# Eight-core adaLN block: the attention rounds put into another order on TensorE, VectorE and ScalarE

## The diff under test

In a round TensorE's key sums move ahead of the carry and of the second half of the value projection: behind four of its eight steps, where they stood behind six. On VectorE the six small steps of the shares are taken apart, and the two halves of the statistics, their merge and the mean of chunk c-2 are put between them; the gates come first, then the second half of the residual of chunk c-2; the score of chunk c-2 and the first half of the residual of chunk c-1 go to the end of the round. On ScalarE the norm of chunk c+1 goes ahead of the variance's square, which is taken of chunk c-3. The eight semaphores of the modulation's first weights become four, each for two transfers. The declaration lists of the semaphores are left out of the diff.

```diff
@@ -318,7 +318,7 @@
 
 def pool_program(e, T, S):
     for s8 in range(8):
-        e.dma_start(T["wq"][s8], T["wmod"][s8 * 128:(s8 + 1) * 128, 0:2048]).then_inc(S[f"wq{s8}"], 16)
+        e.dma_start(T["wq"][s8], T["wmod"][s8 * 128:(s8 + 1) * 128, 0:2048]).then_inc(S[f"wq{s8 // 2}"], 16)
     e.dma_start(T["idb"], T["c_id"]).then_inc(S["consts_pool"], 16)
     e.dma_start(T["Ub"], T["c_U"]).then_inc(S["consts_pool"], 16)
     e.dma_start(T["ones1b"], T["c_ones1"]).then_inc(S["consts_pool"], 16)
@@ -529,12 +529,12 @@
         exps(c)
         if c in RSTD_AT:
             first_rstd(RSTD_AT[c])
-        if c >= 2:
-            second_var(c - 2)
+        if c + 1 < NCH:
+            normed(c + 1)
+        if c >= 3:
+            second_var(c - 3)
         if c == 20:
             second_rstd(0)
-        if c + 1 < NCH:
-            normed(c + 1)
         if c == 1:
             for half, bank in enumerate(("pX", "pCR")):
                 e.wait_ge(S["ga_mm"], half + 1)
@@ -545,8 +545,9 @@
             turned(c + 1)
         if MOD_AT <= c < MOD_AT + 6:
             mod_copy(c - MOD_AT)
+    second_var(NCH - 3)
+    heads_out(NCH - 1)
     second_var(NCH - 2)
-    heads_out(NCH - 1)
     norm_sq(0)
     second_var(NCH - 1)
     second_rstd(1)
@@ -802,15 +803,21 @@
     arguments(1)
     amplitudes(1)
 
+    def first_half(c, h):
+        if h == 0:
+            e.wait_ge(S["x", c % NXS], 16 * (c // NXS + 1))
+            if c > 0:
+                e.wait_ge(S["ln_mv"], c)
+        e.bn_stats(T["bn"][:, 6 * h:6 * h + 6], xrow(T, c)[:, 512 * h:512 * h + 512]).then_inc(S["bn"], 1)
+
+    def first_merge(c):
+        e.wait_ge(S["bn"], 2 * c + 2)
+        e.bn_aggr(T["mv"][:, 2 * c: 2 * c + 2], T["bn"]).then_inc(S["ln_mv"], 1)
+
     def first_stats(c):
-        xc = xrow(T, c)
-        e.wait_ge(S["x", c % NXS], 16 * (c // NXS + 1))
-        if c > 0:
-            e.wait_ge(S["ln_mv"], c)
-        e.bn_stats(T["bn"][:, 0:6], xc[:, 0:512])
-        e.bn_stats(T["bn"][:, 6:12], xc[:, 512:1024]).then_inc(S["dve"], dve.up())
-        e.wait_ge(S["dve"], dve.n)
-        e.bn_aggr(T["mv"][:, 2 * c: 2 * c + 2], T["bn"]).then_inc(S["ln_mv"], 1)
+        first_half(c, 0)
+        first_half(c, 1)
+        first_merge(c)
 
     def first_shift(g):
         e.wait_ge(S["ln_rs"], g + 1)
@@ -878,11 +885,16 @@
         half_gain(T["h2x"][:, 512:1024])
         e.engine_nop().then_inc(S["gbb"], 1)
 
-    def residual(c):
+    def residual_a(c):
         xc = xrow(T, c)
         e.wait_ge(S["o_a"], c + 1)
+        if c > 0:
+            e.wait_ge(S["mean2"], c)
         e.scalar_tensor_tensor(xc[:, 0:512], T["pX"], 1.0, xc[:, 0:512], ALU.mult, ALU.add,
                                accum_out=T["sm"][:, 0:1]).then_inc(S["xh_a"], 1)
+
+    def residual_b(c):
+        xc = xrow(T, c)
         e.wait_ge(S["o_b"], c + 1)
         e.scalar_tensor_tensor(xc[:, 512:1024], T["pCR"], 1.0, xc[:, 512:1024], ALU.mult, ALU.add,
                                accum_out=T["sm"][:, 1:2]).then_inc(S["xh_b"], 1)
@@ -911,26 +923,33 @@
         e.scalar_tensor_tensor(T["jkD"], xrow(T, c), T["nm"][:, c:c + 1], T["Rb"], ALU.add, ALU.mult,
                                accum_out=T["s_sb"][:, c:c + 1]).then_inc(S["s1"], 1)
 
-    def shares(c):
-        dw = T["dw"]
+    def shares_open(c):
         e.wait_ge(S["dens"], c + 1)
         e.wait_ge(S["den_read"], c + 1)
         now, then = T["run"][:, (c % 2) * 16:(c % 2 + 1) * 16], T["run"][:, ((c + 1) % 2) * 16:((c + 1) % 2 + 1) * 16]
-        e.tensor_tensor(T["dc"], T["pTOT"][:, 64:80], now, ALU.add).then_inc(S["dve"], dve.up())
+        e.tensor_tensor(T["dc"], T["pTOT"][:, 64:80], now, ALU.add).then_inc(S["den_s"], 1)
         e.tensor_tensor(then, T["pTOT"][:, 80:96], now, ALU.add).then_inc(S["den_read"], 1)
+
+    def shares_past(c):
         e.wait_ge(S["dw"], c + 1)
-        e.wait_ge(S["dve"], dve.n)
-        e.tensor_tensor(T["dc"], T["dc"], dw[:, 16:32], ALU.mult).then_inc(S["dve"], dve.up())
-        e.wait_ge(S["dve"], dve.n)
-        e.tensor_tensor(T["dc"], T["dc"], dw[:, 0:16], ALU.add).then_inc(S["dve"], dve.up())
-        e.wait_ge(S["dve"], dve.n)
-        e.reciprocal(T["rd"], T["dc"]).then_inc(S["dve"], dve.up())
-        e.wait_ge(S["dve"], dve.n)
+        e.wait_ge(S["den_s"], 4 * c + 1)
+        e.tensor_tensor(T["dc"], T["dc"], T["dw"][:, 16:32], ALU.mult).then_inc(S["den_s"], 1)
+
+    def shares_own(c):
+        e.wait_ge(S["den_s"], 4 * c + 2)
+        e.tensor_tensor(T["dc"], T["dc"], T["dw"][:, 0:16], ALU.add).then_inc(S["den_s"], 1)
+
+    def shares_inverse(c):
+        e.wait_ge(S["den_s"], 4 * c + 3)
+        e.reciprocal(T["rd"], T["dc"]).then_inc(S["den_s"], 1)
+
+    def shares_close(c):
+        e.wait_ge(S["den_s"], 4 * c + 4)
         if c > 0:
             e.wait_ge(S["t1"], c)
             e.wait_ge(S["t2"], c)
-        e.tensor_tensor(T["ab"].rearrange("p (k h) -> p k h", k=2), dw.rearrange("p (k h) -> p k h", k=2),
-                        T["rd"].unsqueeze(1).to_broadcast([128, 2, 16]), ALU.mult).then_inc(S["dve"], dve.up())
+        e.tensor_tensor(T["ab"].rearrange("p (k h) -> p k h", k=2), T["dw"].rearrange("p (k h) -> p k h", k=2),
+                        T["rd"].unsqueeze(1).to_broadcast([128, 2, 16]), ALU.mult).then_inc(S["ab"], 1)
 
     def weighted(c):
         e.wait_ge(S["vals"], c + 1)
@@ -944,7 +963,7 @@
     def own_part(c):
         if c > 0:
             e.wait_ge(S["ot_b"], c)
-        e.wait_ge(S["dve"], dve.n)
+        e.wait_ge(S["ab"], c + 1)
         e.tensor_tensor(heads(T["t2"][:, 0:512], 8), heads(T["pVA"], 8), per_head(T["ab"][:, 0:8], 8), ALU.mult)
         e.tensor_tensor(heads(T["t2"][:, 512:1024], 8), heads(T["pVB"], 8), per_head(T["ab"][:, 8:16], 8),
                         ALU.mult).then_inc(S["t2"], 1)
@@ -972,36 +991,50 @@
 
     scored = 0
     for c in range(NCH):
-        if c >= 2:
-            residual(c - 2)
+        ahead = STATS_AT[c][0] if STATS_AT[c] else None
         gates(c)
         if c >= 2:
+            residual_b(c - 2)
+        shares_open(c)
+        if ahead is not None:
+            first_half(ahead, 0)
+        shares_past(c)
+        if ahead is not None:
+            first_half(ahead, 1)
+        shares_own(c)
+        if c >= 2:
             second_mean(c - 2)
+        if ahead is not None:
+            first_merge(ahead)
+        shares_inverse(c)
         if c == MOD_AT + 2:
             scale_row()
-        while c >= MOD_AT + 2 and scored <= c - 2:
-            score(scored)
-            scored += 1
-        shares(c)
+        shares_close(c)
         weighted(c)
         own_part(c)
         if c == 1:
             out_gain()
         past_part(c)
-        for n in STATS_AT[c]:
+        for n in STATS_AT[c][1:]:
             first_stats(n)
         if c in RSTD_AT:
             first_shift(RSTD_AT[c])
+        while c >= MOD_AT + 2 and scored <= c - 2:
+            score(scored)
+            scored += 1
+        if c >= 1:
+            residual_a(c - 1)
         if c == MOD_AT + 4:
             shift_row()
         if c == MOD_AT + 6:
             gain_row()
-    residual(NCH - 2)
+    residual_b(NCH - 2)
     second_mean(NCH - 2)
     score(NCH - 2)
     second_scale(0)
     second_shift(0)
-    residual(NCH - 1)
+    residual_a(NCH - 1)
+    residual_b(NCH - 1)
     second_mean(NCH - 1)
     score(NCH - 1)
     second_scale(1)
@@ -1092,7 +1125,8 @@
 def pe_program(e, T, S):
     e.wait_ge(S["silu"], 1)
     for s8 in range(8):
-        e.wait_ge(S[f"wq{s8}"], 16)
+        if s8 % 2 == 0:
+            e.wait_ge(S[f"wq{s8 // 2}"], 32)
         for b in range(16):
             m = e.matmul(T["pX"][:, b:b + 1], T["wq"][s8][:, b * 128:(b + 1) * 128], T["csil"][:, s8:s8 + 1],
                          start=(s8 == 0 and b == 0), stop=(s8 == 7), skip_group_check=True)
@@ -1213,11 +1247,10 @@
     for c in range(NCH):
         key_proj(c)
         val_proj(c, 0, 4)
+        key_sums(c)
         if c > 0:
             carry_on(c - 1)
-        val_proj(c, 4, 6)
-        key_sums(c)
-        val_proj(c, 6, 8)
+        val_proj(c, 4, 8)
         if c == 1:
             e.wait_ge(S["wga"], 64)
             for half in range(2):
```

More of the change, by code:

```diff
@@ L53 @@
     "kcol",
-    "ln_mv", "ln_rs", "ln_nb", "hn", "hn_tp", "hTe", "kproj", "vals", "kk_c", "kk_d", "cr", "dw",
-    "dens", "den_read", "cv", "cum", "t2", "t1", "car", "ot_a", "ot_b", "oTe", "o_a", "o_b", "xh_a", "xh_b",
+    "ln_mv", "bn", "ln_rs", "ln_nb", "hn", "hn_tp", "hTe", "kproj", "vals", "kk_c", "kk_d", "cr", "dw",
+    "dens", "den_read", "den_s", "ab", "cv", "cum", "t2", "t1", "car", "ot_a", "ot_b", "oTe", "o_a", "o_b", "xh_a", "xh_b",
     "mean2", "sq2", "s1", "rs2", "cbr", "p2clip",
```

## The computation

```python
mod = (silu(c) @ wmod).reshape(8, 6, 1, 1024)          # sa, ca, ga, sb, cb, gb
h = layernorm(x) * (1 + ca) + sa
cross, diag, extra = exp(clip(h@k1 + p1)), exp(clip(h@k2)), exp(clip(h@k3))   # 16 heads
values = h @ value_weight                               # 16 heads x 64
num = cumsum(cross * values) * exp(clip(p2)) * extra + values * diag
den = cumsum(cross)          * exp(clip(p2)) * extra + diag
x = x + ga * ((num / den) @ output_weight)
h = layernorm(x) * (1 + cb) + sb
scores = coordinate_descent(h @ routing_token)          # top 1024 tokens are routed
x = x + gb * (light_ffn(h) + heavy_ffn(h at those tokens))
```

## Baseline

| what | before |
|---|---|
| median of 3 runs | 967.5 us (965.68 to 967.63) |
| profiled execution, its own time | 968.33 us |
| span in that profile, slowest core | 966.3 us (cores 958.5 to 966.3 us) |
| PE, DVE, ACT busy, share of the span | 79%, 56%, 38% |
| in 400 to 440 us: PE, DVE, ACT busy; granted clock | 36.74, 29.33, 19.87 us; 1.00 |
| in 320 to 360 us: PE, DVE, ACT busy; granted clock | 35.93, 34.92, 21.54 us; 1.00 |
| PE L1179: idle before it, until DVE L941 | 35.0 us, 30 times |
| first and last start of L1179 (the 32 rounds) | 68.8 and 452.6 us |
| DVE, mean of one, 200 to 500 us: L810, L811 (statistics of a half) | 682, 675 ns |
| L813 (their merge), L893 (mean), L927 (reciprocal) | 209, 214, 254 ns |
| L911 (score), L884, L887 (residual halves) | 1284, 680, 688 ns |

### Its profile

The page is one execution under the profiler, slowest core; times in us unless marked ns, Lnnn a source line. Parts: engine busy times, 40 slices in busy tenths (PEclk is TensorE's granted clock), DMA queues, the critical chain, the costliest instruction groups (busy, mean ns, idle before and its releaser), DMA issues.

```text
span 966.3 us, 15148 instructions; the slowest of 8 cores (958.5 to 966.3 us)
## 1 busy us (share of the span) xinstructions
PE 763.1 (79%) x4674; PEld 376.2 (39%) x4674; DVE 540.1 (56%) x1401; ACT 371.3 (38%) x720; POOL 88.3 (9%) x142
## 2 busy tenths in 40 slices
PE   1742688989988999898245667679979999999995
PEld 0621243444454445444122223234434444444442
DVE  2347667888888887777667888888440011100010
ACT  1312243554555555544455455456403310033000
POOL 6101000010000000000111011102301001100001
PEclk9998888999999999999657999989999999999998
DMA  9999990269999990002401254446496002110022
GB/s 174 167 206 221 213 182 27 89 176 110 110 110 110 111 125 8 1 1 32 90 33 66 99 185 168 162 173 218 176 293 239 1 1 44 24 20 1 10 34 44
DMA packets 32976, 102.78 MB, mean 106 GB/s; under 512 B 5377, under 2 KB 6657, under 8 KB 32386
## 3 DMA queue, kind: packets, MB, share of 16 engines
q0 software_dynamic: 17728, 58.99, 37.5%
q1 hardware_dynamic: 14978, 42.80, 12.1%
q10 hardware_dynamic: 192, 0.02, 0.0%
HBM read 108.34 MB, written 46.14 MB: 160 GB/s over the span
## 4 chain that ended last, share of the span: by engine, by line
PE 54%; DVE 19%; issue 15%; DMA 5%; ACT 3%; DVEq 1%; POOL 1%; another core or an unknown queue 1%; ACTq 0%; POOLq 0%
PE pX L1187 6%; PE pX L1320 6%; PE pCR L1320 6%; PE pCR L1187 5%; DMA WVb<-WV 5%; PE pVA L1145 4%; PE pVB L1147 4%; PE pCA L1335 3%; PE pVA L1335 3%; PE pCB L1336 3%; PE pVB L1336 3%; DVE cvt L941 2%; DVE p1s L634 1%; DVE h2x L965 1%; PE pCA L1179 1%
## 5 line engine op out<-in xcount | busy, mean ns | idle before, releaser
L1145 PE MATMUL pVA<-WVb,hT 128*128 128x512 bf16 x256 | 98.6, 385 | 0.3 <-DVE big L949 0.3
L1147 PE MATMUL pVB<-WVb,hT 128*128 128x512 bf16 x256 | 98.2, 384 | 0.0
L1187 PE MATMUL pX<-OWb,ob 128*128 128x512 bf16 x256 | 65.5, 402 | 17.3 <-DVE OWb L858 15.1
L1083 DVE TENSOR_TENSOR h<-pVA,Rb 128x512 f32<-128x512 f32 x4 | 2.8, 692 | 109.0 <-PE pVB L1338 109.0
L1320 PE MATMUL pX<-OWb,x 128*128 128x512 bf16 x256 | 61.4, 383 | 1.8 <-DVE OWb L1073 1.8
L1320 PE MATMUL pCR<-OWb,x 128*128 128x512 bf16 x256 | 61.3, 383 | 0.0
L1187 PE MATMUL pCR<-OWb,ob 128*128 128x512 bf16 x256 | 61.0, 381 | 0.0
L457 ACT ACTIVATE crbf<-kk 128x16 bf16<-128x16 f32 x32 | 6.9, 216 | 134.3 <-DVE kk L903 134.3
L622 ACT ACTIVATE WVb<-pX,hcol 128x512 bf16<-128x512 f32 x16 | 11.0, 687 | 97.6 <-PE pX L1320 97.6
L1187 PEld LDWEIGHTS pX<-OWb,ob 128*128 128x128 bf16 x256 | 25.8, 101 | 50.9 <-issue 23.7
L485 ACT ACTIVATE ob<-pX,bvF 128x128 bf16<-128x128 f32 x128 | 36.5, 368 | 23.3 <-PE pX L1173 23.3
(11 more groups left out here) (329 smaller groups left out, 1798.9 us busy)
## 6 DMA issues: line engine op xcount, KB each, us to landing
x<-x_in SPq DMA_DIRECT2D x32, 512.0 KB, 11.3
d_hw<-hw POOLq DMA_DIRECT2D x8, 2048.0 KB, 89.1
y<-x SPq DMA_DIRECT2D x32, 512.0 KB, 3.6
x<-d_hw POOLq DMA_DIRECT2D x8, 2048.0 KB, 12.9
x<-wmod POOLq DMA_DIRECT2D x24, 512.0 KB, 53.5
d_h<-ob SPq DMA_DIRECT2D x16, 256.0 KB, 2.0
WVb<-WV POOLq DMA_DIRECT2D x4, 512.0 KB, 40.7
OWb<-OW POOLq DMA_DIRECT2D x4, 512.0 KB, 70.1
```

Of the source, the lines that this page charges most:

```text
L1145: e.matmul(T["pVA"], T["hT"][:, j * 128:(j + 1) * 128], T["WVb"][:, j * 1024: j * 1024 + 512], start=(j == 0), stop=(j == 7))
L1147: m = e.matmul(T["pVB"], T["hT"][:, j * 128:(j + 1) * 128], T["WVb"][:, j * 1024 + 512: (j + 1) * 1024], start=(j == 0), stop=(j == 7))
L1187: m = e.matmul(T[bank], T["outT"][:, j * 128:(j + 1) * 128], T["OWb"][:, j * 1024 + half * 512: j * 1024 + half * 512 + 512], start=(j == ...
```

## Forecast, written ahead of the run

No engine was taken as full; a loop between TensorE and VectorE at clock 1.00 set the pace. Rounds with statistics were to win 5.5 us and those without 6 us, sum 11.5 us: 956.5 us, range 951 to 963.

## Timing with the edit

The edit saved 1.7% of the run time.

| | before | after |
|---|---|---|
| median | 967.5 us | 950.45 us |
| ratio, 95% interval | | 0.9826 (0.9805 to 0.9847) |
| spans of the eight cores in the profile | 958.5 to 966.3 us | 939.6 to 946.5 us |

The account below looks back on a forecast made before the run.

Parts of the forecast that it names:

- The loop and its periods: Attention rounds: TensorE and VectorE pace each other through the key sums, 10.74 us a round with or without statistics.
- 0.3 us with statistics: Rounds 4 to 23: key sums 1.29 us earlier less 1.0 us longer share steps, 5.5 us over 20 rounds.
- 0.77 us without: Rounds 24 to 31: the last value step becomes the limit, 342.24 against 343.01, 6 us over 8 rounds.
- 1.55 us of statistics and mean: VectorE's share steps: two statistics halves, merge and mean come in between, weighted values 1.0 us later after filling gaps.
- score and half the residual at the end: End of VectorE's round: done about 0.3 us before the next gates can start, so they cost nothing.
- 0.48 us from the start of the last value step to the weighted values: Rounds without statistics: 0.38 and 0.1 us added to the last value step's start at 341.76 give the new limit.
- the other stages shift whole: Stages outside the attention rounds: they move in time without changing length, so no gain or loss was counted.
- one of 20 equal rounds: Round 4 counted among rounds 4 to 23 with statistics, each to win a net 0.3 us.
- The page's 35.0 us: TensorE's whole wait for the weighted values, taken as the bound on what can be won.
- 0.55 us of filled gaps: VectorE's shares: gaps between dependent small steps that the statistics and mean would fill, taken off their 1.55 us.
- The strongest way to slower: Score and residual half hold the gates up over 1 us, key sums stall TensorE, statistics rounds grow 0.25 us: 972 us.

## Afterwards

### Why the prediction was right in its loop and wrong in its sum

The main cause of the gain is the place of the key sums in TensorE's program. With them alone moved from behind six value steps to behind four, ahead of the carry, the kernel took 0.9862 of its time, by which 13.4 us of the 17 us are won; with them alone put back in the changed kernel it took 1.0179, slower than the kernel before. VectorE's shares waited for them, and in its order the weighted values stood behind the shares. With the key sums alone 1.29 us earlier, TensorE's wait for those values fell from 0.97 to 0.34 us in an ordinary round, and from 35.0 to 17.2 us in all (core 5).

**The loop and its periods.** The prediction said that a loop from the output projection over keys, value steps, key sums, shares and weighted values back to the accumulation sets the pace, and that it would shorten by 0.3 us with statistics and 0.77 us without. Measured over all cores: 4.8 us in 14 rounds, 0.34 each, and 4.8 us in 7 rounds, 0.68 each. It said 1.55 us of statistics and mean put between the share steps would lengthen their way by 1.0 us; it grew by 2.52 - 1.58 = 0.94 us. It said that score and half the residual at the end would be done about 0.3 us ahead of the next gates; VectorE idles 0.35 us there. From round 5 on this makes 0.8 + 1.4 + 4.8 + 4.8 = 11.8 us, against 11.2 forecast for the same rounds (11.5 less 0.3 for round 4). Without statistics the 0.77 us rested on 0.48 us from the start of the last value step to the weighted values, of which 0.1 us had no row behind it; it took 0.62 us. The products were rounded down too: 20 rounds of 0.29 us are 5.8 and 8 of 0.77 are 6.2, so the terms make 12.0 us and not 11.5. Neither matters much for the miss.

**The steps that failed.** The sum took all other stages to stay as long as they were ("the other stages shift whole"), and it took round 4 for one of 20 equal rounds, worth 0.3 us. Both were wrong, by 3.15 and by 2.1 us, and what showed it stood in the diff. Less these two (5.25 us), the time would be about 955.7 us by this estimate, inside the range.

- The end of the attention, 3.15 us, which the sum put at nothing. Before, ScalarE took the variance of chunk 30 ahead of the copy of the last chunk's heads. That variance needs the mean that VectorE forms only after the last products, so the heads lay ready while ScalarE waited, and TensorE waited 2.18 us for the copy instead of 0.59. In the changed kernel the two calls stand the other way round. With only these put back the stretch was 14.60 us against 11.36, and the time 0.9867 of before against 0.9826.
- Round 4, 2.4 us, which the sum put at 0.3. There VectorE catches up on three scores of about 1.4 us each, once the routing row is there. Before, they stood ahead of the shares, and TensorE waited 5.05 us for the weighted values, one of 30 waits that the page adds up to 35.0 us; with the scores last it waited 2.63 us. With this catch-up alone moved in the kernel before, the stretch fell by 3.95 us and the time to 0.9963.

The page's 35.0 us was used as a bound and an even wait was assumed behind it. TensorE's waits by total, times and longest show that one was five times as long as the ordinary 0.97 us. Before, core 5:

```profile
PE pCA L1179 <- DVE cvt L941: 35.0, 30, 5.1
```

and after:

```profile
PE pCA L1213 <- DVE cvt L960: 21.8, 31, 2.6
```

**What the interleaving does.** The prediction took it that the statistics had to stand between the small share steps, at 1.0 us a round, and counted 0.55 us of filled gaps in its favour. The fastest kernel measured has neither. With the key sums, ScalarE's order and round 4 as in the change, and VectorE's rounds as before, the kernel took 0.9772, about 5 us less than the whole change by the ratios (3 us by the stretches of the profiles), and its rounds with statistics 10.21 us against 10.45. Putting score and half the residual ahead of the gates leaves no room for the statistics there: with the shares in one piece and the statistics behind the products, the gates came so late that the key sums waited 0.47 us in the middle of the value projection, and the round grew to 10.84 us. So the interleaving repairs most of what the moved score and residual do, but the two together are a loss of 0.24 us a round. The old order keeps the score between the gates and the shares, while ScalarE takes the exponentials and TensorE the key sums and the rest of the value projection; with early key sums the shares are still done when the last value step is, and the round is nearly as long as TensorE's own work: it was busy 38.6 of 40 us.

**The strongest way to slower** was that the moved score and residual hold up the gates by over 1 us. It did not happen in the change (0.35 us of slack). It is what the kernel with the shares in one piece showed, where the statistics stood ahead of the gates as well: they began 1.07 us later than in the change (6.98 against 5.91 us behind the weighted values), and the round took 10.84 us, 0.05 us more than before. So the mechanism is real and its slack small.

The Trainium skill, page "VectorE: DVE Perf Modes", section "Rules for kernel authors", advises for chained VectorE operations to lower their count and not their semaphores. The traces here show a cost of the dependence for short operations: with 16 columns the next step starts 0.28 us behind one it reads and 0.09 us behind one it doesn't. Closing those gaps was still worth nothing, since they were off the path once the key sums came early: the kernel with the old order and six steps in one piece was the fastest (0.9772).

ScalarE's new order within the rounds brought nothing that shows (143.03 us without it and 142.95 with it over the same 14 rounds), and the four semaphores in place of eight were not tried alone; the stretch that they act in varies by 3 us between kernels alike there.

Left open: how much of the 0.8 us won in round 5 and of the 1.4 us in rounds 6 to 10 belongs to which part, as the modulation's products stand in those rounds; and the 1.4 us from the last residual to the end, which is within what this stretch varies by between kernels that are alike there.

### What to carry to other kernels

In a loop over two engines, look for a small product that the other engine waits for, and move it ahead of large ones that nobody waits for yet; check first that its own input is there by then, because in the middle of a long product it stops the rest of it too. A large step without readers belongs where its engine idles for a partner anyway, and moving it out of such a gap has to be paid elsewhere. Read a steady round, but read the longest single wait, the catch-up rounds and the drain at the end as well: here the two were about a third of the gain.

### What the runs showed of the hardware

TensorE's clock made the late heads at the end of the attention cost about twice their wait. In the kernel before, after a wait of 2.18 us the eight matmuls of 512 columns took 3.42 us and the next eight 1.89 us (core 5), and the granted clock fell to 0.50, that is 1.2 GHz (PEclk, the number ahead of the last two), and was back at 1.00 from 460 us on:

```profile
core 5: us, PE busy (x) PEld busy (x) DVE busy (x) ACT busy (x) POOL busy (x), PEclk, DMA share, GB/s
458.00:459.00 1.00, 1.00 (x4) 0.34 (x3) 0.00 (x0) 0.88 (x1) 0.00 (x0) 0.50 1.03 139
```

After a wait of 0.59 us both took 1.89 us, on all cores. The longer wait does not always bring the clock down. In the kernel with only the catch-up of round 4 moved, which keeps the wait of 2.18 us, both groups took 1.89 us on four of the eight cores:

```profile
452.88 1.89 PE L1190 MATMUL pX<-OWb,ob 128*128 128x512 bf16 x8 [2.19 <-ACT ob L485]
454.61 1.89 PE L1190 MATMUL pCR<-OWb,ob 128*128 128x512 bf16 x8
```

There the wait cost only itself, which is why that kernel's way to the last residual is 13.80 us in the mean and not 14.51. The Trainium skill, page "TensorE: Matmul & The Clock Gate", section "What's actually happening", says that the clock has just these two levels and that the lower one follows on idleness; the trace agrees in both, and shows that idleness of this length can also pass without it.
